# Second layer of a mixture-of-experts MLP: alternating column quarters, bias as a matmul, results through DRAM in parts

**Trace summary.** The page is one execution under the profiler, slowest core; times in us unless marked ns, Lnnn a source line. Parts: engine busy times, 40 slices in busy tenths (PEclk is TensorE's granted clock), DMA queues, the critical chain, the costliest instruction groups (busy, mean ns, idle before and its releaser), DMA issues. The chain is left out here.

```text
span 3928.7 us, 155295 instructions
## 1 busy us (share of the span) xinstructions
PE 3695.3 (94%) x52686; PEld 2845.5 (72%) x52686; DVE 3393.9 (86%) x11800; ACT 3389.0 (86%) x7065; POOL 3072.2 (78%) x3753
## 2 busy tenths in 40 slices
PE   8999999999999999999999999999999999999571
PEld 5777777777777777777777777777777777777351
DVE  7888889988998889889898889988898898998661
ACT  7999988999899989999888898999898998899320
POOL 6888878888888878888887788888787887888406
PEclk9999999999999999999999999999999999999785
DMA  4555555555555545555555555555555555556451
GB/s 134 155 152 152 152 146 144 151 151 155 142 146 153 155 140 152 148 155 151 143 150 142 148 147 142 147 152 155 142 149 148 153 153 142 146 152 186 155 202 48
DMA packets 372586, 583.06 MB, mean 148 GB/s; under 512 B 89136, under 2 KB 91760, under 8 KB 372400
## 3 DMA queue, kind: packets, MB, share of 16 engines
q1 hardware_dynamic: 367024, 572.44, 51.3%
q0 software_dynamic: 4096, 8.32, 0.8%
q10 hardware_dynamic: 1280, 0.53, 0.1%
HBM read 173.05 MB, written 138.94 MB: 79 GB/s over the span
## 5 line engine op out<-in xcount | busy, mean ns | idle before, releaser
L558 POOL TENSOR_SCALAR tn<-arena_a,rstd,nmr 128x128 f32<-128x128 f32 x2048 | 898.9, 453 | 432.9 <-DVE nmr L873 414.4
L743 ACT ACTIVATE arena_b<-arena_d,nmr,rstd 128x128 f32<-128x128 f32 x2048 | 845.2, 489 | 173.6 <-DVE nmr L873 170.1
L582 POOL TENSOR_TENSOR rstd<-vareps,minus_half 128x8 f32<-128x8 f32 (+1 forms) x521 | 849.5, 1631 | 12.2 <-DVE vareps L904 12.1
L570 POOL TENSOR_TENSOR arena_a<-arena_d,bp_sb 128x512 f32<-128x512 f32 x512 | 654.8, 1279 | 63.2 <-POOL tn L558 8.4
L589 POOL TENSOR_TENSOR arena_c<-arena_c,rc 128x512 f32<-128x512 f32 x512 | 541.8, 1058 | 170.3 <-DVE rc L958 170.3
L694 PE MATMUL bank<-wp_sb,oT 128*128 128x128 f32 x4096 | 554.5, 279 | 57.8 <-ACT oT L752 57.0
L850 DVE TENSOR_TENSOR arena_a<-bank,arena_a 128x512 f32<-128x512 f32 x512 | 349.3, 682 | 272.3 <-PE bank L694 271.3
L660 PE MATMUL bank<-arena_b,w_sb 128*128 128x512 f32 x1024 | 577.1, 645 | 1.0 <-ACT arena_b L762 1.0
L653 PE MATMUL bank<-arena_b,arena_c 128*32 128x128 f32 x16384 | 547.3, 274 | 8.2 <-DMA arena_b<-arena_c 7.8
L694 PEld LDWEIGHTS bank<-wp_sb,oT 128*128 128x128 f32 x4096 | 507.4, 195 | 63.7 <-ACT oT L752 63.7
L639 PE MATMUL bank<-arena_a,arena_b 128*32 128x128 f32 x16384 | 551.1, 276 | 2.2 <-ACT bank L766 2.2
(11 more groups left out here) (137 smaller groups left out, 6834.5 us busy)
## 6 DMA issues: line engine op xcount, KB each, us to landing
arena_d<-in_x SPq DMA_DIRECT2D x512, 256.0 KB
arena_a<-arena_b SPq DMA_DIRECT2D x2048, 64.0 KB
arena_b<-arena_c SPq DMA_DIRECT2D x2048, 64.0 KB, 2.0
out<-arena_a SPq DMA_DIRECT2D x512, 256.0 KB, 3.0
arena_a<-in_L_ffn_weight SPq DMA_DIRECT2D x40, 256.0 KB, 7.4
arena_b<-in_L_ffn_weight SPq DMA_DIRECT2D x40, 256.0 KB, 5.6
w1h<-in_L_ffn_weight SPq DMA_DIRECT2D x24, 256.0 KB, 4.2
w2h<-in_L_ffn_weight SPq DMA_DIRECT2D x24, 256.0 KB, 4.6
```

Of the source, the lines that this page charges most:

```text
L558: ins = pool.tensor_scalar(tn[k][:, C * j:C * j + C], t[:, C * j:C * j + C], rstd[i][:, 4 + j:5 + j], nmr[i][:, 4 + j:5 + j], ALU.mult, AL ...
L570: pool.tensor_tensor(b, xin[(u - XT) % 4].rearrange("p (j c) -> p j c", j=J), bp_sb[:, :].unsqueeze(1).to_broadcast([P, J, C]), ALU.add)\
L582: pool.tensor_tensor(rstd[i][:, lo:hi], vareps[i][:, lo:hi], minus_half[:, lo:hi], ALU.pow)\
L743: ins = nc.scalar.activation(xn[i][:, C * j:C * j + C], xin[(u - XN) % 4][:, C * j:C * j + C], ACT.Identity, bias=nmr[i][:, j:j + 1], scal ...
```

**Old kernel.**

- time, median of 3 (lowest to highest): 3923.59 us (3922.44 to 3925.48)
- profiled execution: its own time, its span: 3930.42 us, 3928.7 us
- PE busy: 3695.3 us, 94% of the span
- DVE busy: 3393.9 us, 86%
- ACT busy: 3389.0 us, 86%
- POOL busy: 3072.2 us, 78%
- mean granted TensorE clock: 0.970

**Task.**

```python
x = x + conv(ln_c(x))                                       # windowed attention
t = to_tokens(x)                                            # 16 x 16384 x 128
probs = softmax(einsum('bsd,ed->bse', ln_t(t), gate_w) + gate_b, axis=1)
topv, topi = top_k over the tokens, K = 8                   # for each batch and expert
pooled = einsum('bked,bke->bed', gathered_rows, topv)       # 16 x 64 x 128
h = gelu(einsum('ebd,edh->ebh', [pooled, 1], weight1))      # 64 experts, 128 + 1 -> 512
out = einsum('ebh,eho->ebo', [h, 1], weight2)               # 512 + 1 -> 128
outputs.at[batch, topi].add(out * topv)
x = t + outputs
```

**Change tried.**

- The second layer goes through the experts in an order in which four consecutive ones use four different column quarters, and the inner loop alternates between the quarters. The order of the loaded weights, the columns of `pooledT` and the transposed first bias are permuted to match. Three of the four quarters compute 32 rows, of which 16 are wanted.
- The second bias enters as the first, accumulating matmul of each expert: a one-hot column of the identity times `b2_sb`. The addition on VectorE after the load goes.
- ScalarE copies the next group's hidden rows right after gelu, ahead of the results of the present one. The results leave PSUM in one copy instead of four, are stored in two DMAs instead of four, and are loaded back in four parts, each two groups after its store. The DRAM tensor has 32 rows, to take the unused ones.
- At the start of the block the four candidate copies are issued by ScalarE instead of SyncE, and the first one and a half `select` are placed in VectorE's work for the last pair, one half of it ahead of the ranking. The rows of the last four pairs' tokens are made at other groups.
- The statistics of gathered rows wait for four gathers at a time, and pooling is split into parts that run one after another.

```diff
-    expert_dram = nc.dram_tensor("expert_rows", (B, E, C), F32, kind="Internal").ap()
+    expert_dram = nc.dram_tensor("expert_rows", (32, E, C), F32, kind="Internal").ap()
...
         toku_ready = sem("toku_ready")
-        gathers_in = [sem(f"gathers_in{b}") for b in range(PAIRS)]
...
 
+        def expert(i):
+
+            return 16 * (i // 16) + 4 * (i % 4) + (i % 16) // 4
...
         def load_w1(sp, e):
 
-            sp.dma_start(w1_slot(e), weight1[e, 0:C, :]).then_inc(w1_loaded[e % RING // 2], 16)
...
 
-            sp.dma_start(w2_slot(e), weight2[e, 0:HID, :].rearrange("(p a) o -> p (a o)", a=J))\
+            sp.dma_start(w2_slot(e), weight2[expert(e), 0:HID, :].rearrange("(p a) o -> p (a o)", a=J))\
...
 
-        def stats_of_rows(dve, b):
-
-            dve.wait_ge(gathers_in[b], K8 * 16)
-            for n in range(K8 * b, K8 * b + K8):
+        def stats_of_rows(dve, b, half):
+
...
@@ -411,10 +415,13 @@
                                           op0=ALU.mult, op1=ALU.mult))
             kept(dve)
             keep(dve.tensor_reduce(g_off[:, b:b + 1], g_mean[:, n], X, ALU.add))
-            kept(dve)
+
+        def pool_rows(dve, b, part):
+
             dst = pooled[:, C * b:C * b + C]
-            for k in range(K8):
+            for k in range(2 * part, 2 * part + 2):
                 n = K8 * b + k
+                kept(dve)
                 if k == 0:
                     ins = dve.tensor_scalar(dst, gathered[:, n, :], g_coef[:, n:n + 1], g_off[:, b:b + 1],
                                             ALU.mult, ALU.add)
@@ -423,8 +430,8 @@
                                                    in1=dst, op0=ALU.mult, op1=ALU.add)
                 if k < K8 - 1:
                     keep(ins)
-                    kept(dve)
-            ins.then_inc(pooled_ready, 1)
+                else:
+                    ins.then_inc(pooled_ready, 1)
 
         def wait_uses(eng, s, n, u, k, ring, per, more=0):
...
                 act.wait_ge(gw_turned, 2)
-                nc.scalar.activation(b1T[:, :, :], ps_x[:, 0:J * E].rearrange("p (a e) -> p a e", a=J), ACT.Copy)\
-                    .then_inc(gwT_ready, 1)
+                for g in range(4):
+                    ins = nc.scalar.activation(
+                        b1T[:, :, 16 * g:16 * g + 16].rearrange("p a (l q) -> p a q l", q=4),
+                        ps_x[:, 0:J * E].rearrange("p (a g q l) -> p g a q l", a=J, g=4, q=4)[:, g], ACT.Copy)
...
         ones = sb("ones", [P, 1])
-        TOKENS_AT = {1: (4,), 3: (5,), 5: (6,), 6: (7,)}
...
             def _(sp):
 
-                move_cand(sp, PAIRS - 1)
-
                 for g in range(RING // 8, NE):
                     for e in range(8 * g, 8 * g + 8):
                         if e % 4 == 0:
@@ -1039,13 +1049,6 @@
                     sp.wait_ge(o_done, g - RING // 8 + 1)
                     for e in range(8 * g, 8 * g + 8):
                         load_w2(sp, e)
-
-                for i in range(2):
-                    sp.wait_ge(o_stored[i], 128)
-                for par in range(2):
-                    sp.dma_start(expert_out[64 * par:64 * par + 64, :, :],
-                                 expert_dram.rearrange("(b r) e o -> r e b o", r=2)[par])\
-                      .then_inc(eo_loaded, 16)
 
             @block.gpsimd
             def _(pool):
@@ -1084,19 +1087,24 @@
             @block.vector
             def _(dve):
 
-                def select(b):
+                def select(b, part):
 
                     rows = tok_rows[b % 4]
-                    dve.wait_ge(tokr_copied, b + 1)
-                    for k in range(K8):
+                    if part == 0:
+                        dve.wait_ge(tokr_copied, b + 1)
+                    for k in range(4 * part, 4 * part + 4):
                         n = K8 * b + k
                         dst = wsel[:, b, :] if k == 0 else hits
+                        if k:
+                            kept(dve)
                         keep(dve.tensor_scalar(dst, rows, tokf[:, n:n + 1], top_p[:, n:n + 1],
                                                ALU.is_equal, ALU.mult))
-                        kept(dve)
                         if k:
+                            kept(dve)
                             keep(dve.tensor_tensor(wsel[:, b, :], wsel[:, b, :], hits, ALU.add))
-                            kept(dve)
+                    if part == 0:
+                        return
+                    kept(dve)
                     if b == 0:
                         dve.wait_ge(tri_ready, 4)
                     else:
@@ -1125,32 +1133,34 @@
                         dve.tensor_tensor(rows, ps_r[q][:, :], rows, ALU.add).then_inc(rows_added, 1)
 
                 b = PAIRS - 1
+                select(0, 0)
                 rank_chunks(dve, b)
                 find_tops(dve, b)
                 mark_tops(dve, b)
                 tokens_of_tops(dve, b)
                 weigh_chunks(dve, b)
                 weigh_tops(dve, b)
-                select(0)
-                stats_of_rows(dve, b)
+                select(0, 1)
+                select(1, 0)
+                for half in range(2):
+                    stats_of_rows(dve, b, half)
                 aggregate_stats(dve, b)
-                pool_rows(dve, b)
-                for b in range(1, PAIRS):
-                    select(b)
+                coefs_of_rows(dve, b)
+                for part in range(4):
+                    pool_rows(dve, b, part)
+                select(1, 1)
+                places(0)
+                for b in range(2, PAIRS):
+                    select(b, 0)
+                    select(b, 1)
                     places(b - 1)
-                dve.wait_ge(eo_loaded, 32)
-                dve.tensor_tensor(expert_out[:, :, :], expert_out[:, :, :],
-                                  b2_sb[:, :].unsqueeze(1).to_broadcast([P, PAIRS, C]), ALU.add)\
-                   .then_inc(eo_ready, 1)
-                add_rows(0)
                 places(PAIRS - 1)
-                for b in range(1, PAIRS):
+                for b in range(PAIRS):
                     add_rows(b)
...
             @block.scalar
             def _(act):
-                exp_of_maxima(act, PAIRS - 1)
-                exp_of_tops(act, PAIRS - 1)
+                move_cand(act, PAIRS - 1)
 
                 def rows_of_tokens(b):
                     if b >= 4:
@@ -1158,8 +1168,12 @@
                     act.wait_ge(tokr_done, b + 1)
                     nc.scalar.activation(tok_rows[b % 4], ps_w[:, :], ACT.Copy).then_inc(tokr_copied, 1)
 
-                for b in range(4):
-                    rows_of_tokens(b)
+                rows_of_tokens(0)
+                rows_of_tokens(1)
+                exp_of_maxima(act, PAIRS - 1)
+                exp_of_tops(act, PAIRS - 1)
+                rows_of_tokens(2)
+                rows_of_tokens(3)
...
-                for g in range(NE):
+                def copy_hidden(g):
+
                     for h in range(2):
                         act.wait_ge(h_done, 2 * g + h + 1)
                         if g:
                             act.wait_ge(h_turned, 2 * (g - 1) + h + 1)
                         nc.scalar.activation(h_rows[h][:, :], ps_h[h][:, :], ACT.Copy).then_inc(h_copied, 1)
+
+                def fetch_rows(big):
+
+                    act.wait_ge(o_stored, 32 * (big + 1))
+                    for par in range(2):
+                        p = 64 * par + 16 * big
+                        act.dma_start(expert_out[p:p + 16, :, :],
+                                      expert_dram.rearrange("(b r) e o -> r e b o", r=2)
+                                      [par, 16 * big:16 * big + 16, 0:PAIRS, :]).then_inc(eo_loaded, 16)
+
+                copy_hidden(0)
+                for g in range(NE):
                     for h in range(2):
                         act.wait_ge(h_turned, 2 * g + h + 1)
                         if g >= 2:
@@ -1181,23 +1208,25 @@
                             hid[g % 2][:, 256 * h:256 * h + 256].rearrange("p (q a b) -> p q a b", q=4, a=J),
                             ps_r[h][:, :].rearrange("p (a q d b) -> p q a d b", a=J, q=4, d=2)[:, :, :, 0, :],
                             ACT.Copy).then_inc(h_placed, 1)
+                    act.wait_ge(h_biased, g + 1)
+                    nc.scalar.activation(hid[g % 2][:, :], hid[g % 2][:, :], ACT.Gelu).then_inc(h_ready, 1)
+                    if g + 1 < NE:
+                        copy_hidden(g + 1)
                     for b in TOKENS_AT.get(g, ()):
                         rows_of_tokens(b)
-                    act.wait_ge(h_biased, g + 1)
-                    nc.scalar.activation(hid[g % 2][:, :], hid[g % 2][:, :], ACT.Gelu).then_inc(h_ready, 1)
                     if g % 2:
 
                         big = g // 2
+                        if big:
+                            fetch_rows(big - 1)
                         act.wait_ge(o_done, g + 1)
-                        if big >= 2:
```

(104 more changed lines are left out.)

**Outcome.** The kernel needs nearly the same time, 0.47% less.

| | before | after |
|---|---|---|
| time, median (lowest to highest) | 3923.22 us (3922.44 to 3925.48), 4 executions | 3905.9 us (3905.25 to 3909.83), 4 executions |
| profiled execution: its own time, its span | 3930.42 us, 3928.7 us | 3905.75 us, 3904.0 us |
| mean granted TensorE clock | 0.970 | 0.973 |

The ratio of after to before is 0.9953, 95% interval [0.9937, 0.9969]: the kernel is faster by about 17 to 18 us. The same kernel measured a second time gave 0.9949 [0.9936, 0.9963], 3909.2 against 3927.73 us, about 20 us by the ratio. The time lies inside the stated range, 8 us above the predicted one.

The account below looks back on a forecast made before the run. The prediction took VectorE's selects as the limit: 3737.5 + 1.3 + 6 x 11.6 = 3808.4 us for the last count, spreading at 3809.5 instead of 3835.6. Taking that 26 us off the median gave 3898 us, range 3888 to 3909.

Parts of the forecast that it names:

- TensorE waits 5 us for ScalarE in odd groups: In the expert groups, TensorE's 4.99 us wait in each odd group, while ScalarE copies and stores results, would be taken away.
- VectorE becomes the limit: In the expert groups, each count waits for an 11.6 us select; six after the first count put the last at 3808.4.
- The results hide behind the last select: Between the last second layer and the spreading, 12 us would shrink to an estimated 7 and hide behind VectorE's last select.
- The expert matmuls are no longer on the path: In the expert groups, neither the expert matmuls nor the eight extra bias matmuls per group would bound the time.
- The start of the block costs zero, give or take 2 us: At the block's start, candidates may land sooner but half a select precedes the ranking: taken as zero, within 2 us.
- The pipeline over the blocks stays as it is: In the kernel's part ahead of the experts' block, the change would alter nothing.
- TensorE at the lower clock would cost 5 us: In the groups, TensorE waiting for VectorE might stay at the lower clock: 12.5 us a group, gain 21 us, not 26.
- the last one, from the trace to the time: At the kernel's end, the spreading starting at 3809.5 instead of 3835.6 us, 26 us sooner, was taken off the median time.

**Why the prediction was right in direction and 8 us off in size.**

The words used here: a select is VectorE's building of the selection matrix of one pair of batches, a count is TensorE's pass over it, the spreading is TensorE's work behind the eight groups of experts, which copies their results onto the chosen tokens, and the scatters are the 64 writes of GpSimd that end the kernel. The experts' block is the last part of the kernel, from the first matmul that turns tokens into rows to the end. Two chains lead to the spreading: that of the counts (selects and counts by turns, up to the last count), and that of the results (the last group's second layer, the copy out of PSUM, the store to DRAM and the load back).

The main cause of the outcome: TensorE no longer waits 5 us for ScalarE in three of the eight expert groups, so VectorE's selects set the pace instead of TensorE, and the results of the last group come back sooner. The spreading and the scatters behind it start 20 to 24 us earlier. Counted from the begin of the experts' block, the second layers ran from 40.2 to 132.9 us before and from 41.4 to 111.3 us after: 92.6 us against 69.9. The way from the last of them to the spreading fell from 11.9 to 9.5 us, and the start came 1.1 us later. That is -22.7 - 2.4 + 1.1, up to rounding the 23.9 us that the block differs by in the two profiles.

Which part of the change does it:

| kernel | experts' block, us | time relative to before |
|---|---|---|
| before | 237.8 | 1 |
| before, with the part of the change in the pipeline over the blocks alone | 234.4 | 1.0000 [0.9991, 1.0009] |
| before, next hidden rows copied ahead of the results, alone | 222.4 | 0.9961 [0.9947, 0.9975] |
| changed, hidden rows behind the results again | 217.3 | 0.9950 [0.9933, 0.9966] |
| changed, column quarters one after another | 231.7 | 0.9990 [0.998, 1.0] |
| changed, four more compares per select on VectorE | 229.8 | 0.9982 [0.9972, 0.9991] |
| changed | 213.9 and 214.6 | 0.9953 and 0.9949 |

Each block is from one profile, and two profiles whose groups are alike differ by up to 3.4 us (237.8 and 234.4). By the times the reordering alone has about 15 of the 18 to 20 us, and what the rest adds, 3 to 5 us, lies within the intervals. The bias matmuls, the storing in parts and the placing of the selects were not run alone; what is said of them is read from the traces.

Point by point:

- *TensorE waits 5 us for ScalarE in odd groups; taking that away is a main term.* Right. The reordering alone took 15.4 us off the block (12.0 against the shorter block of before). But its worth depends on the rest: undone in the changed kernel it costs 3.4 us in the profile and nothing in the times, as the wait then falls into time that TensorE spends waiting for VectorE.
- *VectorE becomes the limit, 11.6 us for each select, last count begun at about 3808.4 us.* Right, with three of four distances at 11.5 us and the last count begun at 3808.64; between the first count and the last VectorE had no wait. Adding 13.9 us of compares to VectorE lengthened the block by 15.9 us.
- *The results hide behind the last select.* This step failed, narrowly. I put 7 us between the last second layer and the spreading; it measured 9.5 us, because the store of the results took 5.5 us to land where the last of the four smaller ones of before took 1.7. The spreading began at 3810.9 us instead of the predicted 3809.5. Of these 1.4 us, 0.4 are the wait for the results, 0.8 are the last count, which took 1.87 us at the lower clock where I had 1.1, and 0.2 are its later begin.
- *The expert matmuls are no longer on the path.* Wrong. The results' chain and the count's chain end within 0.4 us of each other in one profile and 1.1 us in the other, the results last, so both are limits at once. With the matmuls of an expert one after another on one quarter, a group's second layer was 2.8 us longer and the block 17.8 us: of 22 us added, only some 4 were slack. VectorE's pace did not need the faster second layer: with the reordering alone the last count began 117.8 us after the block's begin, against 118.6 in the changed kernel. What the second layer (4.2 to 2.8 us for a group, with twice the rows in three quarters and the bias matmuls in it) and the storing in parts bring is on the results' chain: the last second layer ended 111.3 us after the block's begin instead of 117.5, and the way from it to the spreading took 9.5 us instead of 11.7.
- *The start of the block costs zero, give or take 2 us.* Held. The ranking began 7.8 us after the block's begin instead of 6.3, since half a select stands before it now; 0.7 us of the 1.5 were left when the pooled rows were transposed (31.6 against 30.9).
- *The pipeline over the blocks stays as it is.* Held within 3.5 us: its part of the change, put alone into the kernel before, gave a ratio of 1.0000 [0.9991, 1.0009].
- *TensorE at the lower clock would cost 5 us.* It did not come as a whole: from the first layer of the groups to the spreading the mean granted clock was 0.86, against 0.80 before. But behind a wait for VectorE it still fell: 0.96 from 3737.5 to 3787 us, 0.77 from 3786.3 to 3801.3, where the last group's first layer took 3.64 us instead of 1.92. Little of that reached the end, as the next count waited for VectorE all the same (0.86 us).

The term that was mis-sized is the last one, from the trace to the time. I took the 26 us between two marks of one profile off the median of other executions. But that profiled execution of before took 3930.4 us, 7 us above their median: of the 8 us by which the time was off, 1.4 are the later spreading, and nearly all the rest is this excess. The block differed by 23.9 us in the two profiles, and that of before was a long one: a kernel with the same groups had one of 234.4 us, with the lower clock in fewer of its second layers. Where the block begins also wanders: 3685.3 to 3692.9 us over eight profiles. So the same change is worth 20 to 24 us in the block, and 17 to 20 us in the times with an interval of several us.

The Trainium skill, "TensorE: Matmul & The Clock Gate", section "Why this matters for your kernels", says that matmuls with few output rows run concurrently when each goes to its own group of columns, and gives 2.38 times for three of them, of 32 output rows and 512 columns. The runs here agree in kind: 2.45 us against 1.07 us for the same 32 matmuls is 2.3 times, but with four groups, of 128 columns and a new weight load each.

**What to carry to other kernels.**

When a change takes one engine's wait away, ask which chain ends second, and how far behind: two edits that each remove the first limit are not worth their sum (15.4 us alone, at most 3.4 us on top of the rest), and an engine called off the path may have 4 us of slack for 22 us of work. Small matmuls that use a quarter of the columns should alternate between quarters, and the independent work of the next group should be issued ahead of the copies and stores of the present one. A size taken from one profile of a long kernel is to be given with the spread of the executions around it.

**What the runs showed of the hardware.**

- Matmuls of 128 x 32 weights and 128 columns, f32: 2.45 us for 32 in a row on one column quarter, 1.07 us for 32 that alternate between the four, at the same contraction rows and a granted clock of 1.00. That is 77 ns and 33 ns for one, its weight load included. At a granted clock of 0.50 the alternating 32 took 1.93 us. With weights of 128 x 16, one after another on a quarter, 64 took 4.21 us, 66 ns for one.
- One store of 96 partitions x 2 KB (192 KB, beside one of 32 KB) took 5.50 us to land, 5.48 in the second profile, where the last of four stores of 16 partitions x 2 KB took 1.73 us. The load back of 64 KB each took 2.2 us, where the later of two of 256 KB took 4.3. Late in the larger store, from 3805 to 3808 us, the mean busy share of the 16 DMA engines was 0.18, and it was 0.35 while the last stores of before ran (3827.5 to 3828.5 us). That is about 3 engines at work against 5 to 6, an estimate from these shares. The larger store writes three quarters as the outermost of its dimensions, which may be why; no run stores it otherwise, so the cause is not shown.
- Beside each GpSimd operation in the groups one VectorE operation is longer, by 0.65 to 0.92 us, whatever its own length; two of seven in the timeline of all engines after:

```profile
3748.75 1.30 POOL L1071 TENSOR_TENSOR oT<-oT,b1T 128x512 f32<-128x512 f32 x1 [9.49 <-ACT oT L1207]
...
3749.13 1.46 DVE L1112 TENSOR_TENSOR early<-arena_c,tri 128x512 f32<-128x512 f32 x1
...
3755.50 1.21 DVE L1100 TENSOR_SCALAR early<-logits,tokf,top_p 128x512 f32<-128x512 f32 x1
```

  They take 0.69 and 0.55 us otherwise, and one of 0.17 us took 0.87. It is why a select is at 11.5 us and not at 10.8: the one of 12.5 us has two such overlaps, and one with none, in the run with the quarters one after another, took 10.8. The Trainium skill, "GPSIMD Engine Reference", section "Specifications", says that GpSimd shares its SBUF interfaces with VectorE, with contention against VectorE instructions that have two SBUF inputs or use two ports; the first of these two agrees with that, and the second, which reads one large input, was slowed as well.
